# A post-norm RWKV block with a 4-bit feed-forward: scores in one block, feed-forward one step later, a new order on VectorE

## The diff under test

- Scores: one call fills four banks, of which two are the banks of the projections; it waits for that step's rv, tanh and kd to have been read out of them. ScalarE copies the four banks in a row, GpSimd masks them in a row, and the outputs of attention come ahead of the scores.
- Feed-forward: everything from the quantization of x on is one step later (`FFN = 1`), so the program has 40 steps and no longer 39. On TensorE the transposes of the hidden tile stand between the two halves of gate/up.
- VectorE: the x grid is spread over the step and is of the tile before; the attention product of lag 3 stands late in the step, and the mixes behind it.
- Gate: ScalarE's second pass (0.5 tanh + 0.5) is gone; VectorE forms (tanh + 1) x half_pow, where GpSimd had formed sigmoid x pow.
- Start: the first x tile is transposed ahead of the tables; pairs of weights are quantized behind the steps 0 to 3 and not ahead of step 0; ScalarE copies the high part and the full value, and the low parts are formed later, at steps 3 and 4.

```diff
-LAG_MAX = 7
+FFN = 1
+LAG_MAX = 7 + FFN
+        s_bank = (B_PA, B_PB, B_S0, B_S1)
...
 # GpSimd, in a step
+                t = tile(6 + ffn)
...                                       (hq <- h_grid * h_scale, as before)
-                t = tile(1)
-                    g.tensor_tensor(gate_pow[:, t.c % 4], sig_g[:, t.c % 2], pow_t, ALU.mult
-                                    ).then_inc(gate_pow_ready, 1)
+                if not general:
+                    scale_x(tile(5), general)
                 t = None if general else tile(2)
                 if t is not None:
+                    mask(t, 0)
+                    mask(t, 1)
                     mask(t, 2)
                     mask(t, 3)
...
 # ScalarE, start and step
                         s.copy(gu_hi[:, k, cols], w_bank[n % 2][:, 0:hi - lo]).then_inc(gu_hi_ready, 1)
-                        act.wait_ge(w_moved, n + 1)
+                        s.copy(gu_full[:, k, lo:hi], w_bank[n % 2][:, 0:hi - lo]
+                               ).then_inc(w_moved, 1)
...
-                    s.activation(sig_g[:, t.c % 2], sig_g[:, t.c % 2], ACT.Copy, bias=0.5, scale=0.5
-                                 ).then_inc(sg_ready, 1)
...
 # TensorE
-            def scores_of(t, half):
-                if half == 0:
-                    wait(pe, rv_ready, t.count(1, 1))
-                    wait(pe, r_par_ready, t.count(2, 2))
-                wait(pe, s_moved, t.count(QUADS, 2 * half))
+            def scores_of(t):
+                wait(pe, rv_ready, t.count(1, 2))
+                wait(pe, r_par_ready, t.count(2, 4))
+                wait(pe, tanh_ready, t.count(1, 2))
+                wait(pe, kd_ready, t.count(1, 2))
+                wait(pe, ln2_step, t.count(LN2, 1 - (5 + FFN) * LN2))
+                wait(pe, h_t_ready, t.count(2, -8 - 2 * FFN))
+                wait(pe, s_moved, t.count(QUADS, 0))
                 for hf in range(KC):
-                    for i in range(2):
-                        q = 2 * half + i
+                    for q in range(QUADS):
                         rows = slice(32 * q, 32 * q + 32)
-                        mm = t_.matmul((B_S0, B_S1)[i][:, hf * 256:hf * 256 + 256],
+                        mm = t_.matmul(s_bank[q][:, hf * 256:hf * 256 + 256],
...
 # TensorE, order of a step (calls only)
-  transpose x(0); W_o(4); transpose xq(5); project r,v,g,k(1); sums(3); scores(2, 0); outs(3);
-  gate_up(5, 0); transpose v(1); scores(2, 1); gate_up(5, 1); transpose hq(6); down(6)
+  transpose x(0); W_o(4); transpose xq(6); project r,v,g,k(1); sums(3); outs(3); scores(2);
+  gate_up(6, 0); transpose hq(7); transpose v(1); gate_up(6, 1); down(7)
...
 # VectorE, order of a step (calls only)
-  attn(4); state part(4); hgrid 0; s_half, state(4); u2(7); hgrid 1; norm3 0; hgrid 2; norm3 1;
-  norm1 0; xq_lo(5); mix R; norm3 2; hgrid 3; norm1 1; mix V; norm1 2; u1; hgrid 4; u; hgrid 5;
-  norm2 0; hgrid 6; norm2 1; kd(1); norm2 2; mix G; mix K; gated 0; xgrid(4) 0 to 6; gated 1
+  hgrid 0; hgrid 1; u2(8); hgrid 2; norm3 0; norm1 0; hgrid 3; xgrid(5) 0; norm1 1; norm3 1;
+  norm1 2; norm3 2; xq_lo(6); u1; hgrid 4; xgrid 1; u; kd(1); gate_pow(1); hgrid 5; xgrid 2;
+  norm2 0; hgrid 6; norm2 1; xgrid 3; norm2 2; attn(3); state part(3); gated 0; xgrid 4; mix R;
+  s_half; xgrid 5; mix V; state; xgrid 6; mix G; mix K; gated 1
...
+                    v.scalar_tensor_tensor(gate_pow[:, t1.c % 4], sig_g[:, t1.c % 2], 1.0, half_pow,
+                                           ALU.add, ALU.mult).then_inc(gate_pow_ready, 1)
...
 # VectorE, start
-                weights(0, 1)
-                run_tiles(dve, lambda tile: step(tile, general), general, early=early)
+                for m in range(2):
+                    if c == 3 + m and not general:
+                        low_parts(m)
+                if c < 4 and not general:
+                    weights(2 * c)
```

More of the change, by code:

```diff
@@ L47, in count, with first @@
         return min(value, per_tile * B * TPB) if isinstance(value, int) else value
+    def first(self):
+        return isinstance(self.b, int) and self.b == 0 and self.c == 0
     def affine(self, per_batch, more):
@@ L91, in run_tiles, with turn_at @@
         whole(tile_at(last, c))
+def turn_at(stage, general):
+    return 0 if general else (2, 3, 4)[stage]
 def either_path(eng, flag, run):
@@ L122, in build @@
         minus = sb("minus", [P, 1])
-        idle = sb("idle", [P, 4])
+        idle = sb("idle", [P, 8])
         mu = sb("mu", [P, 4, KC])
@@ L314, in step @@
                     sp.dma_start(x_tok[:, t.c, :], x_rows[t.count(1, 0)]).then_inc(x_in[t.c], 16)
-                t = tile(7)
+                t = tile(7 + FFN)
                 if t is not None:
@@ L373, in mask, with scale_x @@
                                 ).then_inc(s_masked, 1)
+            def scale_x(t, general):
+                if t is not None:
+                    wait(pool, xquant_step, t.count(QN, QN))
+                    wait(pool, xq_tr, t.count(1, 1 - (2 if general else TPB)))
+                    nb = C // BLK
+                    g.tensor_tensor(blocks(xq[:, t.c], nb), blocks(x_grid, nb),
+                                    per_block(x_scale, nb), ALU.mult).then_inc(xq_ready, 1)
             def step(tile, general):
+                ffn = 0 if general else FFN
                 t = tile(0)
@@ L381, in step @@
                                     x_t[:, t.c % 2, :, 1:P + 1], ALU.subtract).then_inc(shifted, 1)
+                    if not general and t.b == 0 and 1 <= t.c <= 4:
+                        dequantize(2 * t.c - 2)
+                        dequantize(2 * t.c - 1)
+                        if t.c == 4:
+                            pad_hidden()
                 t = tile(4)
@@ L436, in dequantize, with pad_hidden @@
                                 per_block(q_scale[0:rows, n % 4], nb), ALU.mult).then_inc(q_ready, 1)
+            def pad_hidden():
+                pool.wait_ge(q_ready, len(pieces))
+                g.memset(hq[:, :, HID:HPAD], 0.0).then_inc(zeroed, 1)
+                pool.wait_ge(zeroed, 3)
             def early(c):
[L439 to L444, removed]
+                if c == 0:
+                    for n in range(len(pieces)):
+                        dequantize(n)
+                    pad_hidden()
             pool.wait_ge(zeroed, 2)
@@ L451, in run @@
                 if general:
-                    g.memset(pow_t, 1.0).then_inc(pow_reset, 1)
-                    pool.wait_ge(pow_reset, 1)
-                run_tiles(pool, lambda tile: step(tile, general), general, early=early)
+                    g.memset(half_pow, 0.5).then_inc(pow_reset, 1)
+                run_tiles(pool, lambda tile: step(tile, general), general,
+                          early=early if general else None)
             pool.wait_ge(flag_ready, 2)
@@ L483, in move_gate_up @@
                 n = 5 + 4 * m
+                wait(act, gu_lo_ready, KC * m)
                 for k in range(KC):
@@ L520, in step @@
                 o_used, u_used = (attn_ready, attn_ready) if general else (o_done, u_done)
+                ffn, x_slots = (0, 4) if general else (FFN, TPB)
                 t = tile(0)
[L522 to L530, removed]
+                if t is not None and not t.first():
+                    move_x(t)
+                t = tile(5 + ffn)
                 if t is not None:
@@ L551, in step @@
                                  ACT.Tanh, scale=0.5).then_inc(tanh_ready, 1)
-                    wait(act, tanh_ready, t.count(1, 1))
-                    s.activation(sig_g[:, t.c % 2], sig_g[:, t.c % 2], ACT.Copy, bias=0.5, scale=0.5
-                                 ).then_inc(sg_ready, 1)
+                t = tile(7 + ffn)
+                if t is not None:
+                    wait(act, rstd2_ready, t.count(1, 1))
+                    wait(act, y_stored[t.c % 2], t.affine(16 * TPB // 2, 16 * (t.c // 2) + 1))
+                    normalised(y_out[:, t.c % 2], u2, 2, y_ready)
                 t = None if general else tile(2)
@@ L558, in step @@
                     score(t, 1)
-                t = tile(7)
-                if t is not None:
-                    wait(act, rstd2_ready, t.count(1, 1))
-                    wait(act, y_stored[t.c % 2], t.affine(16 * TPB // 2, 16 * (t.c // 2) + 1))
-                    normalised(y_out[:, t.c % 2], u2, 2, y_ready)
-                t = tile(5)
+                    score(t, 2)
+                    score(t, 3)
+                t = tile(5 + ffn)
                 if t is not None:
                     gate(t, 0)
[L568 to L587, removed]
+                t = tile(6 + ffn)
                 if t is not None:
@@ L594, in step @@
                            ).then_inc(h_t_ready, 1)
+                t = tile(1)
+                if t is not None:
+                    wait(act, v_tr, t.count(1, 1))
+                    wait(act, u_used, t.count(1, -3))
+                    s.copy(v_tok[:, t.c % 4], B_T[:, 0:C]).then_inc(v_tok_ready, 1)
```

(180 more changed lines are left out.)

219 lines of the change are left out of this document (82 added, 137 removed).

## The program it belongs to

```python
xx = concat([x[:, 1:2], x[:, :-1]], 1) - x
r, k, v = ((x + xx * mix_i) @ W_i.T for i in (r, k, v))
g = sigmoid((x + xx * mix_g) @ W_g.T)
w = exp(-exp(time_decay))
# per head of 16 channels (16 heads), over time:
#   state = state * w[:, None] + k[:, None] * v[None, :];  out = state @ r
y = (attn * g) @ W_o.T
x = layernorm(x + layernorm(y) * gamma + beta)
# feed-forward: q(.) scales each block of 16 by max/6 and rounds to the grid of FP4 (0 .5 1 1.5 2 3 4 6)
h = silu(q(x) @ q(w_gate).T) * (q(x) @ q(w_up).T)          # 704 wide
x = layernorm(x + q(h) @ q(w_down).T)
```

## The kernel as it stood

| | before |
|---|---|
| time, median of 3 runs | 657.91 us (657.86 to 657.99) |
| profiled execution | 656.57 us, span 654.6 us |
| TensorE busy (matmuls) | 569.1 us, 87% |
| VectorE busy | 510.9 us, 78% |
| ScalarE busy | 277.2 us, 42% |
| GpSimd busy | 330.4 us, 50% |
| GpSimd product of the hidden grid by its scales (L408), one | 1.383 us |
| GpSimd gate_pow product (L414), one | 0.732 us |
| ScalarE second pass over the gate (L553), one | 0.417 us |
| chain of work that ended last: TensorE, VectorE, ScalarE | 79%, 9%, 5% |

### Profiler output for the unedited kernel

How to read it: one execution, slowest core, us unless ns; L and a number is a source line. 1 busy time by engine, 2 the same in 40 slices (tenths; PEclk the granted TensorE clock), 3 DMA queues, 4 the chain that set the end, 5 groups by cost and what they waited for, 6 DMA issues and landing times.

```text
span 654.6 us, 14594 instructions
## 1 busy us (share of the span) xinstructions
PE 569.1 (87%) x5120; PEld 477.9 (73%) x5120; DVE 510.9 (78%) x1506; ACT 277.2 (42%) x637; POOL 330.4 (50%) x471
## 2 busy tenths in 40 slices
PE   1468589999999999999999999999999999987754
PEld 1356467888878888888888888888888888876643
DVE  2988667888878888888888888888788888778751
ACT  1235255444444455444445444444445544432211
POOL 2234344555555555555555555555565555544321
PEclk9687689999999999999999999999999999999896
DMA  7300000000000000000000000000000000000000
GB/s 191 102 2 1 9 10 3 1 18 17 19 17 18 18 17 19 18 17 18 17 11 9 17 18 19 18 17 17 18 18 18 9 11 10 9 10 10 9 9 20
DMA packets 14046, 13.13 MB, mean 20 GB/s; under 512 B 2576, under 2 KB 13712, under 8 KB 13968
## 3 DMA queue, kind: packets, MB, share of 16 engines
q1 hardware_dynamic: 13968, 12.13, 6.2%
HBM read 7.93 MB, written 4.19 MB: 19 GB/s over the span
## 4 chain that ended last, share of the span: by engine, by line
PE 79%; DVE 9%; ACT 5%; POOL 2%; issue 2%; DMA 1%; SPq 0%; DVEq 0%; POOLq 0%; ACTq 0%
PE bank L734 20%; PE bank L867 14%; PE bank L677 9%; PE bank L752 9%; PE bank L716 4%; PE bank L804 4%; PE bank L759 4%; PE bank L769 4%; PE bank L859 3%; ACT hq_t L591 3%; PE bank L704 2%; DVE mix L1044 2%; PE bank L694 1%; POOL rstd L353 1%; PE bank L814 1%
## 5 line engine op out<-in xcount | busy, mean ns | idle before, releaser
L371 POOL TENSOR_SCALAR_AFFINE_SELECT scores<-scores 128x512 f32<-128x512 f32 x128 | 89.0, 708 | 81.0 <-ACT scores L508 80.4
L867 PE MATMUL bank<-down_t,hq_t 128*128 128x256 f32 x384 | 94.1, 396 | 21.6 <-ACT hq_t L591 21.6
L353 POOL TENSOR_TENSOR rstd<-veps,neg_half 128x1 f32<-128x1 f32 x96 | 77.8, 810 | 66.9 <-DVE veps L994 66.1
L867 PEld LDWEIGHTS bank<-down_t,hq_t 128*128 128x128 f32 x384 | 72.0, 194 | 38.3 <-ACT hq_t L591 29.4
L1044 DVE SCALAR_TENSOR_TENSOR mix<-shift,mu,x_t 128x128 f32<-128x128 f32 x256 | 82.5, 374 | 2.6 <-POOL shift L380 2.6
L508 ACT COPY scores<-bank 128x512 f32<-128x512 f32 x128 | 68.8, 590 | 34.5 <-PE bank L677 32.7
L752 PE MATMUL bank<-mix,proj_t 128*128 128x128 f32 x512 | 70.2, 295 | 10.5 <-DVE mix L1044 10.5
L734 PE MATMUL bank<-gu_hi,xq_hi 128*128 128x352 f32 x256 | 68.4, 349 | 11.2 <-DVE late L1092 6.4
L380 POOL TENSOR_TENSOR shift<-x_t 128x256 f32<-128x256 f32 x32 | 20.1, 629 | 112.6 <-ACT x_t L529 111.3
L752 PEld LDWEIGHTS bank<-mix,proj_t 128*128 128x128 f32 x512 | 66.1, 209 | 12.1 <-DVE mix L1044 11.1
L677 PE MATMUL bank<-r_par,rv 32*128 32x256 f32 x512 | 72.5, 400 | 0.8 <-ACT scores L508 0.8
(11 more groups left out here) (123 smaller groups left out, 1160.2 us busy)
## 6 DMA issues: line engine op xcount, KB each, us to landing
x_tok<-in_L_attn_x_dram SPq DMA_DIRECT2D x32, 128.0 KB, 2.3
out_dram<-late_down SPq DMA_DIRECT2D x32, 128.0 KB, 1.7
late_down<-in_L_ffn_w_down_dram SPq DMA_DIRECT2D x1, 704.0 KB, 8.6
late<-in_L_ffn_w_gate_dram SPq DMA_DIRECT2D x1, 640.0 KB, 7.1
late<-in_L_ffn_w_up_dram SPq DMA_DIRECT2D x1, 640.0 KB, 7.3
scores<-in_L_attn_W_r_dram SPq DMA_DIRECT2D x1, 256.0 KB, 5.0
scores<-in_L_attn_W_v_dram SPq DMA_DIRECT2D x1, 256.0 KB, 5.3
scores<-in_L_attn_W_g_dram SPq DMA_DIRECT2D x1, 256.0 KB, 5.5
```

What stands on the lines that cost most here:

```text
L353: g.tensor_tensor(rstd[:, i:i + 1], veps[:, i:i + 1], neg_half, ALU.pow).then_inc((rstd_ready, x_rstd, y_rstd)[i], 1)
L371: g.affine_select(out=a, in_=a, compare_op=ALU.is_ge, fill=0.0, base=0, pattern=[[0, 4], [1, P]], channel_multiplier=-1).then_inc(s_masked, 1)
L867: mm = t_.matmul(B_PA[:, 0:C], hq_t[:, t.c % 2, j], down_t[:, j], start=(j == 0), stop=(j == NH - 1))
```

## A guess before measuring

TensorE was taken to bound the steady stage, busy 65.30 of 68 us. From 657.9 us, less 13 in the steady stage, less 8 at the start, plus 4 at the end, came 641 us, range 627 to 655.

## On the chip

Run time went down by 6.3%.

The changed kernel takes 617.05 us (median) against 657.95 us before: ratio 0.9367, 95% interval 0.9322 to 0.9412.

What follows compares the result with a forecast made beforehand.

Steps and rivals of the forecast that it cites:

- the shorter start: Start: mixes ahead of the first weight quantization, and copies no longer waiting for the low parts, worth an estimated 8 us.
- the longer drain: End of the kernel, where no engine is full: the extra lag adds a partly hidden step, about 4 us.
- the wait that vanished: Steady stage: TensorE's 0.67 us a tile idle, the down projection waiting for ScalarE's copies of the transposed hidden tile, should vanish.
- the term of the steady stage: Steady stage: a tile goes from 16.95 to 16.45 us, 0.5 us x 26 full tiles = 13 us gained.
- TensorE's own work stays the same, about 16.3 us a tile: Steady stage: the change leaves TensorE's own work per tile as it was, about 16.3 us.
- A loop through VectorE can take its place: Steady stage: u2, hidden grid, GpSimd's product, transposes, second half of gate/up, down projection, u2; 16.2 us, as long as TensorE's work.
- The way to slower: Scores wait for another tile's kd, tanh and rv copies; late kd makes the loop 17.2 us, kernel 664 us; slower 0.12.
- The gate, which the forecast counted only as VectorE work: VectorE's loop, u2 to the end of the hidden grid: the new gate product comes in, about 0.5 us.

## Review

### Why the prediction was wrong in size

It called the direction, faster, and it saw the shorter start, the longer drain and the wait that vanished; the term of the steady stage, 33.5 of the 41 us, it put at 13.

**The step that failed: "TensorE's own work stays the same, about 16.3 us a tile".** It did not: with TensorE's waits taken off, a tile fell from 16.82 to 15.89 us. The main cause of the 41 us is on TensorE: the scores matmuls use only 32 rows of the array each, and four of them on different groups of rows and different banks run in the time that two took, which left room for the hidden transposes in a gap that the second block of scores had filled. A block of eight records over two row groups took 1.13 us, and there were two a tile; a block of sixteen over four row groups takes 1.15 us. That is 1.11 us of work less on each of 32 tiles, some 35 us in all, and TensorE's busy time fell by 32.6 us (569.1 to 536.5). With the scores alone put back into two blocks of two row groups the kernel took 655.62 us in place of 617.05. The forecast saw in the change of the scores only new waits, and left their price as it was. The page TensorEngine Tiling (Array Packing) of the Trainium skill says, under Key Properties, that different tiles of the array can load and multiply in parallel, and under Restrictions and Gotchas that different row tiles write to different banks. The trace agrees with the first (1.15 us for twice the matmuls); all kernels here give each row group of a block its own bank, so no run tests the second.

**The work saved pays only because its gap was filled.** The second half of gate/up can't start until ScalarE and VectorE have emptied the banks of the first. In the steady steps of all eight kernels that were run it starts 1.27 us after the end of the first half (medians 1.27 and 1.28), whatever stands between: ScalarE's silu starts 0.04 us behind that end, VectorE's product ends at 1.12 us, and TensorE goes on 0.15 us later. Before, the second block of scores stood in that gap, where it cost nothing, and the transposes of the hidden tile with the wait behind them took 1.49 us a tile outside it. The change took the block out and put these transposes there. Of the 1.28 us that a tile lost, these are the 1.49, less 0.28 us by which the projections start later, behind VectorE's u2 (the sum of the down projection and its input); the rest is small. With these transposes alone put back ahead of the down projection the kernel took 660.38 us, no faster than before (657.95): TensorE's work was still the lower 15.87 us a tile, and it waited 1.05 us between the halves and 0.68 us for the copies. With both put back a tile took 17.60 us, as with either. A tile less TensorE's waits is 15.8 to 16.0 us in the five kernels with one block of scores and 16.8 to 16.9 in the three with two, while the waits go from 0.33 to 1.73 us. So the parts are not terms of a sum: each of them, missing, costs all of the steady gain.

**The wait for the copies of the hidden tile should vanish: right.** It fell from 21.6 us in all (32 times) to 0.7 us. Part of it came back as waits that had not been there: 0.33 us a tile after, against 0.68 before. The forecast had allowed for about 0.15.

**A loop through VectorE can take its place, 16.2 us: not what holds the tile.** Its length was judged near the tile that came (16.22 us), but its first part, from u2 to the end of the hidden grid, was put at 8.3 us (its terms add up to 8.2) and measured 7.6, and VectorE has room in a tile: it waits about 1.4 us for ScalarE's silu. When the scores were put back into two blocks, the tile rose to 17.64 us, and VectorE's busy share fell. What VectorE does hold is small: its u2 delays the projections by the 0.28 us above. Work of 16.3 and a loop of 16.2 gave an estimate of 16.45 us a tile, near the measured 16.22 for the wrong reason. The tile before was read wrongly beside it: 16.95 us, from one step without state matmuls, where the mean is 17.50. Hence 0.5 us a tile and 13 us forecast, where 25 steady steps gave 33.5 us.

**The start, 8 us forecast: the right place, too small.** It gave 12.6 us. With the first pair of weights quantized ahead of the first mixes again, the kernel took 628.69 us, 11.6 more: VectorE has the same work, but TensorE starts its first projections at 29.9 us and not at 22.7. The copies without the wait for the low parts, which the forecast counted too, and the earlier first transpose are left with about 1 us: with the first pair ahead again, the start was 103.4 us against 104.7 before.

**The drain, 4 us forecast: 6.5 us.** The feed-forward one step later was not undone by itself, so that this is its price is argued from the program's extra step.

**The way to slower, scores that wait for a late kd, did not come true.** TensorE's waits ahead of the scores for kd add up to 2.9 us in the whole kernel, three times, the last at 115 us. The place is a tight one, though: with the hidden transposes late and the output matmuls of attention moved from ahead of the scores, TensorE waited 0.50 us a tile there.

**The gate, which the forecast counted only as VectorE work, is worth something.** With ScalarE's second pass and GpSimd's product back, and VectorE's product out, the kernel took 624.73 us, 7.7 more. In the steady stage, 3.1 of these us, the projections started 0.10 us a step later, behind VectorE's u2.

**Left open:** whether the kernel before would have gained from four row groups within its two banks. It wasn't tried, so the runs do not separate the four row groups from the four banks: two row groups would write to one bank at once. Nor is shown how much of the gate's 7.7 us is ScalarE's and how much GpSimd's, and why the drain differs by up to 11 us between kernels that differ only in the order of a step (117.3 us, and 128.5 with the hidden transposes late).

### What to carry to other kernels

When a change groups small matmuls in another way, price them anew: look in the timeline at how long a block of n lasts, and count how many row groups and banks it uses at once; here the mean of one record, 400 ns in both kernels, didn't show the difference. On an engine that sets the pace, write down for each wait between two dependent blocks what fills it; a piece of work that is made shorter or moved may have been the filler, and its gain is then lost in a wait. Take a tile's time from a mean over many steps, and if the chain that ended last names an engine that is half idle, raise the work of the engine that you suspect and see whether the time follows.

### What the runs showed of the hardware

VectorE's mixes became slower without a change of their own: 478 ns in the mean, 374 before. In one step after, on VectorE and then on GpSimd (timelines):

```profile
347.00 0.61 DVE L1083 SCALAR_TENSOR_TENSOR mix<-shift,mu,x_t 128x128 f32<-128x128 f32 x2
...
348.99 2.26 DVE L1083 SCALAR_TENSOR_TENSOR mix<-shift,mu,x_t 128x128 f32<-128x128 f32 x4
```

```profile
346.29 0.26 POOL L377 TENSOR_SCALAR nmr<-mv,rstd 128x1 f32<-128x1 f32 x1
349.16 0.66 POOL L392 TENSOR_TENSOR xq<-x_grid,x_scale 128x256 f32<-128x256 f32 x1 [2.61 <-DVE x_grid L942]
349.77 2.55 POOL L383 TENSOR_SCALAR_AFFINE_SELECT scores<-scores 128x512 f32<-128x512 f32 x4
```

Two mixes take 0.61 us while GpSimd is idle; four take 2.26 us, nearly twice as long each, while its product and masks run. The page SBUF — State Buffer of the Trainium skill says, under Who interferes with whom, that a VectorE instruction with two SBUF inputs contends with a GpSimd instruction that reads SBUF; the trace agrees, as the mixes read shift and x_t, and the masks read the scores. What it cost is not shown. TensorE waited for no mix between 150 and 480 us; but in the step shown VectorE went without a pause from these mixes to u2, and for u2 TensorE's projections waited 2.0 us in that time.
